# Three hand-overs between the stages of a two-layer kernel, put in another order

## The chip, the cores and the metric

The kernel runs on one core of a Trainium2 chip. The metric is the device time of one execution in microseconds (us), lower is better. It is one program for the whole model: tower, first attention, first feed-forward stage, second attention, second feed-forward stage.

## The reference, cut to what matters

```python
h = tower(x, ...)                                        # (64, 256, 64): 16384 tokens of 64 floats
h = h + attn0(layernorm(h), w_qkv, w_proj, b_proj, rel_bias)   # windows of 64, 8 heads of 8
h = h + ffn0(layernorm(h), ...)
h = h + attn1(layernorm(h), qkv_w, qkv_b, proj_w, proj_b, rpb_table)   # windows of 256
h = h + ffn1(h, ...)                                     # top 2 of 8 experts

def ffn0(x, ...):
    feat = mean(x, axis=0)                               # over the 64 sequences
    w = softmax(feat @ Wr + br)                          # gates: 8 experts, one set per position
    h = relu(bn1(einsum('bfd,edh->bfeh', x, W1) + b1))
    h = relu(bn2(einsum('bfeh,ehk->bfek', h, W2) + b2))
    y = einsum('bfeh,ehd->bfed', h, Wo) + bo
    return einsum('bfed,fe->bfd', y, w)
```

The gates of ffn0 need the mean over all sequences, so they can be worked out only once the first attention has ended.

## The kernel before

Each stage gives each engine a list of instructions; the engines meet through semaphores, and an engine's queue is in order, so an instruction that waits holds all behind it.

**The order inside an attention.** `in_turn` (L618) walks a counter k; in step k it issues every stage of an engine's list `ORDER0` or `ORDER1` for the pair `k + ahead`. A pair is 512 tokens, 32 pairs in each attention. `in_order` also takes extra work (`beside`) to be issued at the end of a given step. For one pair the path is: load (POOL issues the DMA), `stats` and `moments` (DVE), `norm` (POOL: subtract L1270, power L1274, multiply L1278), `turn` (PE, L1543), copy (ACT), `project` (PE, L1551), `part0` (ACT), `rest` (DVE, L1358), `mid` (ACT), `lo` (POOL, L1287), `spread` to and `fetch` from DRAM (SP, L1228 and L1243), scores `S0` (PE, L1583).

**Tower to first attention.** After the barrier POOL clears `feat4` and the four `kst` (L1324), and then begins its list, whose first item is the load of pair 0 (L1263). DVE clears five `va` (L1438, L1442), cuts the bias into parts (L1447 on), and begins its list. The folding of the later stages' weights lies in the list as extra work: PE `later.turned` (L1910 on) after step 0, DVE `later.columns` (L1923 on) after its first step, POOL `later.powers` (L1941) after step 2, DVE `later.scales` (L1951 on) after step 3, PE `later.products` after step 1, DVE `later.folded` after step 4.

**First attention to ffn0.** `ffn0` works on 16 blocks of 1024 tokens and 4 expert pairs p in each. At its start PE does `att.turn_bias` (L1132), `turn(0)` (L2244, which waits for the load, DVE's moments and POOL's norm of block 0), then all of `gate.tensor` (L2042, L2046, L2052, L2058), then `first(0, 0)` (L2255). DVE does its half of the gates after `stats`, `moments` of block 0 and `att.bias_turned`.

**ffn0 to second attention.** The generators `steps` give out the second attention's stages one by one; `advance(ahead, n)` issues n of them inside ffn0's loop, `drain` the rest afterwards. Before, in block 15: PE one at each p and one after (`turn` 0, `project` 0, `v` 0, `turn` 1, `project` 1), ACT 1, 1, 2, 1 (`copy_turned` 0, `part0` 0, `mid` 0 and `copy_v` 0, `copy_turned` 1), DVE `rest(0)` at p = 1 and `stats`, `moments` of pair 1 at p = 2, SP five (three `spread`, two `fetch`) behind the store of block 14 and ahead of that of block 15; POOL's `lo(0)` comes in `drain`.

Of the kernel before, what the change touches and what calls it, by code (L numbers as in the profile page):

```python
# [669 lines left out]
def attention1(nc, ctx, sem, K, A, slots, h_in, h_out, ps, given):  # L670
# [312 lines left out]
    def tensor(pe):  # L983
# [8 lines left out]

        def turn(p):
            pe.wait_ge(sem("xn"), p + 1)
            front_bank_free()
            for s in range(2):
                last = nc.tensor.transpose(fb[:, s * P:(s + 1) * P],
                                           xn[p % 2][:, 2 * s:2 * s + 2, :].rearrange("p q e -> p (q e)"),
                                           K.ident[:, :])
            last.then_inc(sem("xT_ps"), 1)  # L1000
# [160 lines left out]
def attention0(nc, K, A, slots, h_in, h_out, feat, later):  # L1161
# [8 lines left out]

    T, Z = 4, 2
    W = 64
    NTP = T * P
    NPR = NTOK // NTP
# [3 lines left out]
    with ExitStack() as ctx:  # L1180
# [36 lines left out]
        with nc.Block() as block:  # L1217
# [40 lines left out]
            def _(pool):  # L1258
# [61 lines left out]

                nc.gpsimd.memset(feat4[:, :, :], 0.0).then_inc(sem("feat0"), 1)
                pool.wait_ge(sem("feat0"), 1)
                for u in range(4):
                    nc.gpsimd.memset(kst[u][:, :, :], 1.0).then_inc(sem("ones"), 1)  # L1324
                in_order(ORDER0["POOL"], {"load": load, "norm": norm, "lo": low, "keep": keep, "insert": insert,
                                          "tally": tally}, NPR, {2: lambda: later.powers(pool)})
                pool.wait_ge(sem("feat"), NPR)
                nc.gpsimd.tensor_tensor(feat[:, :, :], feat4[:, 0:2, :], feat4[:, 2:4, :], ALU.add)

# [1 line left out]
            def _(dve):  # L1331
# [102 lines left out]
                    nc.vector.tensor_scalar(trs[u][:, 0, :], tmv[u][:, :, 1], EPS, None, ALU.add) \  # L1434
                        .then_inc(sem("tvar"), 1)

                for u in range(5):
                    nc.vector.memset(va[u][:, :, :, :, :], 0.0).then_inc(sem("pad"), 1)  # L1438
                dve.wait_ge(sem("pad"), 5)
                for u in range(5):  # L1440
                    for x in range(2):
                        nc.vector.memset(va[u][half[x], :, :, :, 16 * x:16 * x + 1], 1.0).then_inc(sem("pad"), 1)  # L1442
                link = Chain(dve, sem("bias"))
                for k, full in enumerate((A.biasS, A.biasT)):
                    if all(ON_DVE[k]):
# [13 lines left out]
                          "finish": finish, "tstats": tally_stats, "tmoments": tally_moments}  # L1459
                for z in range(Z):  # L1460
                    stages[f"M{z}"], stages[f"A{z}"] = maxima(z), add_bias(z)
                in_order(ORDER0["DVE"], stages, NPR, {2: lambda: later.columns(dve, tchunk), 3: lambda: later.scales(dve),
                                                   4: lambda: later.folded(dve, tchunk)})

            @block.scalar
# [63 lines left out]
            def _(pe):  # L1529
# [139 lines left out]
                          "V0": values(0), "V1": values(1), "O2": turn_values, "O4": turn_out, "O6": output}  # L1669
                for z in range(Z):  # L1670
                    stages[f"S{z}"], stages[f"T{z}"] = scores(z), weights(z)
                in_order(ORDER0["PE"], stages, NPR, {0: lambda: later.turned(pe, tchunk), 1: lambda: later.products(pe, tchunk)})


def attention_sets(nc, ctx, K):
# [321 lines left out]
def ffn0_gate(nc, ctx, sem, K, F, W, ps):  # L1997

    def sb(n, shape):
        return ctx.enter_context(nc.sbuf_tensor("fg_" + n, shape, F32))  # L2000

    featT = sb("featT", [V, 2, P])
    lg, st = sb("lg", [P, 2, NE]), sb("st", [P, 2, 2])
    gw, gwT = sb("gw", [P, 2, NE]), sb("gwT", [NE, 2, P])
    half = [slice(q * V, (q + 1) * V) for q in range(2)]
    wide, back = ps.wide[2], ps.back

    def vector(dve):
# [12 lines left out]
        dve.wait_ge(sem("lge"), 1)  # L2021
        step(nc.vector.tensor_reduce(st[:, 0, :], lg[:, :, :], AX.X, ALU.add))
        step(nc.vector.reciprocal(st[:, 1, :], st[:, 0, :]))
        step(nc.vector.tensor_tensor(gw[:, :, :], lg[:, :, :],
                                     st[:, 1, :].unsqueeze(2).broadcast_to([P, 2, NE]), ALU.mult))
        dve.sem_inc(sem("gw"), 1)
        dve.wait_ge(sem("gwp"), 1)
        step(nc.vector.tensor_copy(gwT[:, :, :].rearrange("p q n -> p (q n)"), back[0:NE, 0:2 * P]))
        for c in range(2):
            step(nc.vector.tensor_copy(F.gate[:, 4 * c:4 * c + 4, :].rearrange("p e n -> p (e n)"), wide[:, c, :]))  # L2030
        dve.sem_inc(sem("gwT"), 1)
        dve.wait_ge(sem("corrp"), 1)
        step(nc.vector.tensor_copy(F.corr[:, :, :].rearrange("p q n -> p (q n)"), wide[:, 0, 0:2 * V]))
        dve.sem_inc(sem("corr"), 1)

    def scalar(act):
        act.wait_ge(sem("lg"), 1)
        nc.scalar.activation(lg[:, :, :], lg[:, :, :], ACT.Exp).then_inc(sem("lge"), 1)

    def tensor(pe):  # L2040
        for q in range(2):
            last = nc.tensor.transpose(back[0:V, q * P:(q + 1) * P], F.feat[:, q, :], K.ident[:, :])  # L2042
        last.then_inc(sem("featp"), 1)
        pe.wait_ge(sem("featT"), 1)
        for q in range(2):
            last = nc.tensor.matmul(wide[:, 0, q * NE:(q + 1) * NE], featT[:, q, :], W.wr[:, :], start=True, stop=True)  # L2046
        last.then_inc(sem("lgp"), 1)
        pe.wait_ge(sem("gw"), 1)
# [6 lines left out]
        last.then_inc(sem("gwp"), 1)  # L2055
        pe.wait_ge(sem("gwT"), 1)
# [8 lines left out]
    me.vector, me.scalar, me.tensor, me.corr_kept = vector, scalar, tensor, corr_kept  # L2065
    return me


def ffn0(nc, sem, K, F, B, h_in, h_out, ps, gate):
# [11 lines left out]
    def sync(sp, ahead):  # L2081
        for b in range(4):
            sp.dma_start(hin[b][:, :, :], hi_v[b]).then_inc(sem(f"hin{b}"), 16)
        for b in range(NBLK):
            if b + 4 < NBLK:
                sp.wait_ge(sem("kept"), b + 1)
                sp.wait_ge(sem("centred"), b + 1)
                sp.dma_start(hin[b % 4][:, :, :], hi_v[b + 4]).then_inc(sem(f"hin{b % 4}"), 16)
            if b == NBLK - 1:
                advance(ahead, 5)  # L2090
            sp.wait_ge(sem("hout"), b + 1)
            sp.dma_start(ho_v[b], hout[b % 2][:, :, :]).then_inc(sem(f"stored{b % 2}"), 16)

    def gpsimd(pool, att, ahead):
# [30 lines left out]
        for b in range(NBLK):  # L2125
# [2 lines left out]
                norm(b + 2)  # L2128
            if b < 3:
                att.ones(pool, b)  # L2130
            if b == NBLK - 3:
                advance(ahead, 2)
            if b == NBLK - 2:
                advance(ahead, 1)

    def vector(dve, att, ahead):
        def stats(b, part):
# [31 lines left out]
        def finish(b):  # L2169
# [3 lines left out]
            if b >= 2:  # L2173
# [2 lines left out]
                                    hres[u][:, :, :].rearrange("p t e -> p (t e)"), ALU.add) \  # L2176
                .then_inc(sem("hout"), 1)

        for b in range(2):
            stats(b, 0)  # L2180
            stats(b, 1)
            moments(b)
            if b == 0:
                att.bias_turned(dve)
                gate.vector(dve)
        for b in range(NBLK):
            for p in range(NPAIR):
                gates(b, p)
# [9 lines left out]
                    att.bias_parts(dve)  # L2198
                if p == 3 and b == 6:
                    att.bias_stacks(dve)  # L2200
                if p == 1 and b == NBLK - 2:
                    advance(ahead, 2)
                if p == 1 and b == NBLK - 1:
                    advance(ahead, 1)
                if p == 2 and b == NBLK - 1:
                    advance(ahead, 2)
        finish(NBLK - 1)

    def scalar(act, ahead):
# [11 lines left out]
        def gather(b):  # L2221
            act.wait_ge(sem("yT_ps"), b + 1)
            nc.scalar.copy(yT[:, :].rearrange("p (q n) -> p q n", q=2), py[:, :, 0:256]).then_inc(sem("yT"), 1)

        turned(0)
        gate.scalar(act)
        for b in range(NBLK):
            for p in range(NPAIR):
                relu(b, p)
# [1 line left out]
                    gather(b - 1)  # L2231
                if p == 2 and b + 1 < NBLK:
                    turned(b + 1)
                if b == NBLK - 1:
                    advance(ahead, (1, 1, 2, 1)[p])
        gather(NBLK - 1)

    def tensor(pe, att, ahead):
# [48 lines left out]
        def tail(b):  # L2287
# [7 lines left out]
                        yT[:, q * 256 + s * P:q * 256 + (s + 1) * P], K.ident[:, :])  # L2295
            last.then_inc(sem("y_ps"), 1)

        att.turn_bias(pe)
        turn(0)
        gate.tensor(pe)  # L2300
        first(0, 0)
        for b in range(NBLK):
            for p in range(NPAIR):
# [10 lines left out]
                    turn(b + 1)  # L2314
                if p == 2 and b >= 1:
                    tail(b - 1)
                if b == NBLK - 1:
                    advance(ahead, 1)
        third(NBLK - 1, NPAIR - 1)
        advance(ahead, 1)  # L2320
        tail(NBLK - 1)

    me = Consts()
# [369 lines left out]
def last_three(nc, K, A1, F, G, W, slots, h1, h2, h3, h_out):  # L2693

    with ExitStack() as ctx:
# [13 lines left out]
        def tail_read(eng):  # L2709
            eng.wait_ge(s0("hout"), NBLK)  # L2710

        after0.load, after0.back_bank = pair_stored, tail_read

        def block_stored(eng, b):
            for u in range(4):
# [105 lines left out]
```

## Time and profile before

| what | value |
|---|---|
| median of 3 runs | 2046.52 us (2045.16 to 2054.61) |
| the profiled execution | 2041.95 us, of which the span 2039.8 us |
| mean granted TensorE clock | 0.916 |
| busy: PE, DVE, ACT, POOL | 82%, 70%, 46%, 38% of the span |

The span runs from the first to the last instruction; 2.15 us lie around it. A share of busy time is a mean over five stages with different limits, so it tells little about a change at the seams. The three seams lie at about 340, 781 and 1037 us.

### The profile page before, as it was taken

The numbers are of one execution on the slowest core, as the hardware profiler recorded it, in microseconds if no ns is written. First come the engines' busy times: TensorE is split into PE (matmuls) and PEld (weight loads), VectorE is DVE, ScalarE is ACT, GpSimd is POOL, SyncE is SP. The second block draws the span as 40 slices with busy tenths as digits, with TensorE's granted clock in tenths as the row PEclk, the third lists the DMA queues.
The fourth block names the chain that finished last, engine by engine and source line by source line (L and its number), as shares of the span: only waits on it lengthen the run. The fifth ranks groups of instructions, "written<-read, shape, count | busy, mean of one in ns | idle before, by whom it ended". The sixth has DMA issues, their size and how long they took to land.

```text
span 2039.8 us, 47087 instructions
## 1 busy us (share of the span) xinstructions
PE 1665.3 (82%) x18662; PEld 827.6 (41%) x18662; DVE 1418.8 (70%) x3463; ACT 931.2 (46%) x1331; POOL 777.8 (38%) x1017
## 2 busy tenths in 40 slices
PE   2866695577877784989959999999998789999997
PEld 1533364355555552434324444444444322222222
DVE  3454477578888763666569999999998356666554
ACT  0043410244444441545426777777666444444443
POOL 0033324467777752433334444444332122222220
PEclk9877797599999986999968999999999789999999
DMA  3000001455555531111133333333334000000000
GB/s 71 1 0 0 0 37 52 119 150 163 167 158 172 152 95 31 32 32 43 32 112 91 111 111 111 111 111 111 110 105 113 9 14 22 21 21 22 21 16 16
DMA packets 166633, 146.15 MB, mean 72 GB/s; under 512 B 92127, under 2 KB 145554, under 8 KB 166418
## 3 DMA queue, kind: packets, MB, share of 16 engines
q1 hardware_dynamic: 152724, 132.47, 22.8%
q0 software_dynamic: 9216, 9.50, 1.8%
q8 instruction: 146, 2.39, 0.5%
q10 hardware_dynamic: 4478, 1.22, 0.3%
q14 instruction: 69, 0.57, 0.1%
HBM read 70.72 MB, written 71.31 MB: 70 GB/s over the span
## 4 chain that ended last, share of the span: by engine, by line
PE 39%; DVE 13%; DMA 3%; issue 3%; ACT 1%; POOL 1%; SPq 1%; DVEq 0%; POOLq 0%
PE wide L2598 6%; PE back L2625 6%; DVE a_mx L882 5%; PE back L1097 4%; PE wide L2255 3%; PE wide L2267 3%; DMA a_qst<-slots 3%; PE wide L2280 3%; PE wide L1062 2%; PE wide L2608 2%; DVE wide L879 2%; PE wide L1030 1%; DVE a_m L895 1%; PE wide L1070 1%; DVE f_act L2481 1%
## 5 line engine op out<-in xcount | busy, mean ns | idle before, releaser
L882 DVE TENSOR_REDUCE a_mx<-wide 128x4 f32<-128x1024 f32 x256 | 309.7, 1219 | 13.8 <-PE wide L1030 9.4
L965 ACT ACTIVATE a_pr<-wide 128x1024 f32<-128x1024 f32 x256 | 261.9, 1023 | 109.3 <-PE wide L1077 66.6
L2481 DVE TENSOR_TENSOR f_act<-f_act,wide 128x1024 f32<-128x1024 f32 x128 | 156.0, 1219 | 126.1 <-ACT f_act L2540 103.8
L2540 ACT ACTIVATE f_act<-wide,w_f1b 128x1024 f32<-128x1024 f32 x128 | 139.4, 1115 | 62.6 <-PE wide L2598 62.5
L790 POOL TENSOR_TENSOR a_parts<-a_rest,a_parts 128x512 bf16<-128x512 f32 x32 | 36.8, 1151 | 318.1 <-ACT a_parts L939 318.1
L1097 PE MATMUL back<-a_pr,a_va 128*32 128x256 f32 x2048 | 146.6, 407 | 5.8 <-DVE a_hout L915 5.8
L2163 DVE SCALAR_TENSOR_TENSOR f_act<-wide,f_nt,f_gate 128x512 f32<-128x512 f32 x128 | 90.2, 746 | 82.6 <-PE wide L2267 82.6
L2598 PE MATMUL wide<-f_xT,w_f1w 64*128 64x512 f32 x512 | 146.1, 647 | 0.0
L2625 PE MATMUL back<-f_act,w_f1w 128*64 128x512 f32 x512 | 138.1, 618 | 0.4 <-DVE f_act L2481 0.4
L1030 PE MATMUL wide<-a_kst,a_qst 48*128 48x256 bf16 x1024 | 104.0, 284 | 41.9 <-DMA a_qst<-slots 28.0
L2217 ACT ACTIVATE f_act<-wide,f_t,f_s 128x512 f32<-128x512 f32 x128 | 92.6, 774 | 79.9 <-PE wide L2255 79.9
L1062 PE MATMUL wide<-a_qst,a_kst 50*128 50x256 bf16 x1024 | 103.1, 280 | 6.5 <-ACT a_pr L965 4.8
L2398 POOL TENSOR_SCALAR f_v<-f_v 128x8 f32<-128x8 f32 x32 | 6.3, 196 | 248.6 <-ACT f_v L2530 247.2
L879 DVE TENSOR_TENSOR wide<-wide,a_biasS 128x512 f32<-128x512 f32 x128 | 88.4, 690 | 9.9 <-PE wide L1030 9.8
L436 POOL TENSOR_TENSOR gel<-gel 128x496 f32<-128x496 f32 (+1 forms) x24 | 32.1, 1340 | 154.3 <-DVE gel L455 153.3
L804 POOL DMA_DIRECT2D a_qst<-a_mT x128 | 71.4, 562 | 32.8 <-ACT a_mT L955 30.7
L1367 DVE TENSOR_TENSOR a_s<-a_s,a_biasS 128x1024 f32<-128x1024 f32 x64 | 78.3, 1223 | 6.2 <-PE a_s L1583 6.2
L1097 PEld LDWEIGHTS back<-a_pr,a_va 128*32 128x32 f32 x2048 | 58.3, 113 | 59.4 <-issue 40.9
L1370 DVE TENSOR_REDUCE a_mx<-a_s 128x16 f32<-128x1024 f32 x64 | 78.4, 1225 | 2.2
L2267 PE MATMUL wide<-f_act,f_w 64*64 64x512 f32 x512 | 72.3, 635 | 8.6 <-DVE f_act L2163 6.8
L2255 PE MATMUL wide<-f_xT,f_w 64*128 64x512 f32 x256 | 74.8, 662 | 5.5 <-ACT f_act L2217 5.5
L1573 PE MATMUL a_t<-a_bias,a_twice 128*64 128x512 bf16 x512 | 75.3, 420 | 3.2 <-ACT a_pr L1510 3.1
(418 smaller groups left out, 3602.0 us busy)
## 6 DMA issues: line engine op xcount, KB each, us to landing
slots<-a_parts SPq DMA_DIRECT2D x128, 192.0 KB, 4.0
a_kst<-slots SPq DMA_DIRECT2D x128, 192.0 KB
a_qst<-slots SPq DMA_DIRECT2D x128, 192.0 KB
slots<-a_parts SPq DMA_DIRECT2D x128, 128.0 KB, 2.9
slots<-a_parts SPq DMA_DIRECT2D x128, 64.0 KB, 2.9
f_hin<-h_attn SPq DMA_DIRECT2D x32, 256.0 KB, 3.2
h_tower<-lg SPq DMA_DIRECT2D x16, 256.0 KB, 2.0
a_hin<-h_tower POOLq DMA_DIRECT2D x32, 128.0 KB, 5.4
```

What stands on the lines that cost most here:

```text
L879: nc.vector.tensor_tensor(blk, blk, A.biasS[:, 4 * c:4 * c + 4, :], ALU.add) \
L882: nc.vector.tensor_reduce(mx[g % 2][:, t, :, 2 * c:2 * c + 2], f, AX.X, ALU.max) \
L965: nc.scalar.activation(pr[g % 2][:, s, :, :].rearrange("p h n -> p (h n)"), banks(tchunk), ACT.Exp).then_inc(sem("p"), 1)
L1030: last = nc.tensor.matmul(chunk[n % 2][:, q, a * NU:(a + 1) * NU], qst[p % 3][rows, 2 * c + a, b:b + P], kst[p % 3][rows, 2 * c + a, toks(g)],
L1062: last = nc.tensor.matmul(tchunk[:, q, a * NU:(a + 1) * NU], kst[p % 3][rows, 2 * c + a, b:b + P], qst[p % 3][rows, 2 * c + a, toks(g)], s ...
L1097: last = nc.tensor.matmul(ob[32 * j:32 * j + 32, c * NU:(c + 1) * NU], va[p % 4][:, 2 * (g % 2) + t, h, :], pr[g % 2][:, 2 * t + c, j, :], ...
L2255: last = nc.tensor.matmul(pl1[:, q, :], F.w1[half[q], 2 * p:2 * p + 2, :].rearrange("p e h -> p (e h)"), xT[b % 2][half[q], :], start=True ...
L2267: last = nc.tensor.matmul(pl2[half[q], s, :], F.w2[half[s], p, :], h1[p % 2][half[s], q, :], start=True, stop=True, tile_position=(64 * s, ...
L2481: nc.vector.tensor_tensor(act2[e % 2][:, :, :], act1[e % 2][:, :, :], pg[:, :, :], ALU.mult) \
L2540: nc.scalar.activation(act1[e % 2][:, :, :].rearrange("p q n -> p (q n)"), ph[e % 2][:, :, :].rearrange("p q n -> p (q n)"), ACT.Gelu, bia ...
L2598: last = nc.tensor.matmul(ph[e % 2][:, q, :], w1[half[q], e, :], xT[b % 2][half[q], :], start=True, stop=True, tile_position=(64 * q, 0))
L2625: last = nc.tensor.matmul(py[half[q], :], w2[:, e, :], act2[e % 2][:, q, :], start=False, stop=e == NE - 1, tile_position=(0, 64 * q))
```

## The change

- Tower to attention 0: POOL issues the loads of pairs 0 to 2 before it clears `kst`; PE's `later.turned` and DVE's `later.columns` come before the lists; the clearing of `va` moves behind DVE's first step; `later.powers` moves from step 2 to step 1.
- Attention 0 to ffn0: the gates' code is cut in pieces; the mean, the logits and the softmax stand ahead of `turn_bias` and `turn(0)`, the spreading of the gates between `turn_bias` and `turn(0)`, the correction behind `turn(0)`.
- ffn0 to attention 1: most stages are issued a block or half a block sooner; `lo(0)`, `load(2)` and `norm(1)` move into block 15, `part0(1)` too. `turn(0)` of the attention gets one more wait, for ffn0's last use of the shared bank.

```diff
@@ attention0, POOL
+                for p in range(AHEAD):            # AHEAD = 3
+                    load(p)
                 for u in range(4):
                     nc.gpsimd.memset(kst[u][:, :, :], 1.0).then_inc(sem("ones"), 1)
-                in_order(ORDER0["POOL"], {"load": load, ...}, NPR, {2: lambda: later.powers(pool)})
+                in_order(ORDER0["POOL"], {"load": load_rest, ...}, NPR, {1: lambda: later.powers(pool)})
@@ attention0, DVE (pads() is the clearing of va, which stood ahead of the bias parts)
-                in_order(ORDER0["DVE"], stages, NPR, {2: lambda: later.columns(dve, tchunk), 3: ...scales, 4: ...folded})
+                later.columns(dve, tchunk)
+                in_order(ORDER0["DVE"], stages, NPR, {2: pads, 3: ...scales, 4: ...folded})
@@ attention0, PE
-                in_order(ORDER0["PE"], stages, NPR, {0: lambda: later.turned(pe, tchunk), 1: ...products})
+                later.turned(pe, tchunk)
+                in_order(ORDER0["PE"], stages, NPR, {1: ...products})
@@ ffn0, SP
+            if b == NBLK - 2:
+                advance(ahead, 3)
             if b == NBLK - 1:
-                advance(ahead, 5)
+                advance(ahead, 2)
@@ ffn0, POOL
+            if b == NBLK - 4:
+                advance(ahead, 2)
             if b == NBLK - 3:
-                advance(ahead, 2)
-            if b == NBLK - 2:
                 advance(ahead, 1)
+            if b == NBLK - 1:
+                advance(ahead, 3)
@@ ffn0, DVE
+        gate.vector(dve)
         for b in range(2):
             stats(b, 0); stats(b, 1); moments(b)
             if b == 0:
                 att.bias_turned(dve)
-                gate.vector(dve)
+                gate.vector_spread(dve)
...
-                if p == 1 and b == NBLK - 2:
+                if p == 1 and b == NBLK - 3:
                     advance(ahead, 2)
-                if p == 1 and b == NBLK - 1:
-                    advance(ahead, 1)
-                if p == 2 and b == NBLK - 1:
-                    advance(ahead, 2)
+                if p == 3 and b == NBLK - 2:
+                    advance(ahead, 3)
@@ ffn0, ACT
+        gate.scalar(act)
         turned(0)
-        gate.scalar(act)
...
-                if b == NBLK - 1:
-                    advance(ahead, (1, 1, 2, 1)[p])
+                if b >= NBLK - 2:
+                    advance(ahead, ((0, 0, 1, 1), (2, 0, 1, 1))[b - NBLK + 2][p])
@@ ffn0, PE
+        gate.tensor(pe)
         att.turn_bias(pe)
+        gate.tensor_spread(pe)
         turn(0)
-        gate.tensor(pe)
+        gate.tensor_corr(pe)
         first(0, 0)
...
-                if b == NBLK - 1:
-                    advance(ahead, 1)
+                if b >= NBLK - 2:
+                    advance(ahead, ((0, 0, 1, 1), (1, 0, 1, 1))[b - NBLK + 2][p])
         third(NBLK - 1, NPAIR - 1)
-        advance(ahead, 1)
         tail(NBLK - 1)
@@ attention1, PE, turn(p)
+            if p == 0:
+                given.front_bank(pe)              # waits for f0 "xT" >= NBLK
```

## Rows read from the trace of the kernel before

**Rows 1.** The page, the span in 40 slices of 51 us.
```profile
PEclk9877797599999986999968999999999789999999
```

**Rows 2.** Timeline 340 to 352: start us, length us, engine, line, operation [idle before].
```profile
340.01 0.91 DVE L1438 MEMSET a_va<- 128x1024 f32 x1 [3.77 <-PEq L39]
340.09 7.04 POOL L1324 MEMSET a_kst<- 128x2048 bf16 x4
...
346.93 0.25 DVE L1447 CAST a_parted<-a_biasT 128x64 bf16<-128x64 f32 x1
347.09 1.76 POOL L1263 DMA_DIRECT2D a_hin<-h_tower  x2
...
349.94 0.61 DVE L1336 BATCH_NORM_STATS2 a_stat<-a_hin 128x6 f32<-128x64 f32 x4 [0.47 <-DMA a_hin<-h_tower]
...
351.05 0.61 POOL L1270 TENSOR_TENSOR a_xn<-a_hin,a_mv 128x256 f32<-128x256 f32 x1 [2.21 <-DVE a_mv L1345]
```

**Rows 3.** Timeline 353 to 387, the first two pairs of attention 0.
```profile
353.41 0.69 PE L1543 MATMUL a_f<-ident,a_xn 128*128 128x128 f32 x2 [22.62 <-POOL a_xn L1278]
...
356.56 0.29 PE L1910 MATMUL a_t<-ident,w_rows 20*128 20x20 f32 x1
356.67 0.69 ACT L1476 ACTIVATE a_parts<-a_f,a_qkb 128x512 bf16<-128x512 f32 x1 [2.16 <-PE a_f L1551]
...
361.28 0.18 DVE L1923 COPY w_col<-a_t 128x20 f32<-128x20 f32 x1 [10.11 <-PE a_t L1916]
...
364.29 0.59 DVE L1336 BATCH_NORM_STATS2 a_stat<-a_hin 128x6 f32<-128x64 f32 x4
...
365.41 0.74 DVE L1358 SCALAR_TENSOR_TENSOR a_rest<-a_f,a_qkb,a_parts 128x512 f32<-128x512 f32 x1
...
366.88 1.15 POOL L1287 TENSOR_TENSOR a_parts<-a_rest,a_parts 128x512 bf16<-128x512 f32 x1 [13.53 <-ACT a_parts L1481]
...
373.73 0.16 DVE L1951 TENSOR_TENSOR f_s<-w_sc,w_col 128x4 f32<-128x4 f32 x1 [7.58 <-POOL w_sc L1943]
...
380.42 0.74 DVE L1358 SCALAR_TENSOR_TENSOR a_rest<-a_f,a_qkb,a_parts 128x512 f32<-128x512 f32 x1
...
386.99 0.64 PE L1583 MATMUL a_s<-a_kst,a_qst 48*64 48x64 bf16 x32
```

**Rows 4.** Timeline 781 to 805, the start of ffn0.
```profile
781.12 1.94 PE L1132 MATMUL wide<-ident,a_biasS 128*128 128x128 f32 x8 [11.60 <-PEq L39]
...
791.44 1.12 PE L2244 MATMUL front<-ident,f_xn 128*128 128x128 f32 x4 [8.38 <-POOL f_xn L2109]
792.35 0.63 PE L2042 MATMUL back<-ident,f_feat 128*64 128x128 f32 x2
...
796.22 3.27 PE L2052 MATMUL wide<-ident,fg_gw 128*64 128x128 f32 x16 [1.66 <-DVEq L2026]
...
801.83 0.41 DVE L2028 COPY fg_gwT<-back 8x256 f32<-8x256 f32 x1 [5.72 <-PE back L2054]
...
804.39 1.13 PE L2255 MATMUL wide<-f_xT,f_w 64*128 64x512 f32 x4
```

**Rows 5.** Timeline 1017 to 1045, block 15 of ffn0 and the first scores.
```profile
1017.64 1.13 PE L2255 MATMUL wide<-f_xT,f_w 64*128 64x512 f32 x4 [1.81 <-ACT f_act L2217]
...
1023.83 1.73 PE L2255 MATMUL wide<-f_xT,f_w 64*128 64x512 f32 x4 [2.12 <-ACT f_act L2217]
...
1031.34 1.09 PE L2267 MATMUL wide<-f_act,f_w 64*64 64x512 f32 x8 [1.82 <-ACT f_act L2217]
...
1035.95 0.60 PE L2293 MATMUL back<-ident,f_yT 128*128 128x128 f32 x4
...
1037.53 1.44 SPq L745 DMA_DIRECT2D a_qst<-slots  x2
...
1044.83 1.03 PE L1030 MATMUL wide<-a_kst,a_qst 48*128 48x256 bf16 x8 [6.12 <-DMA a_qst<-slots]
```

**Rows 6.** A stretch of attention 0: us, busy PE, PEld, DVE, ACT, POOL, clock, DMA share, GB/s.
```profile
410.00:420.00 10.00, 8.54 (x238) 5.61 (x232) 6.63 (x18) 5.54 (x11) 6.05 (x8) 1.00 0.56 171
```

More of the change, by code:

```diff
@@ L1161, in attention0 @@
 def attention0(nc, K, A, slots, h_in, h_out, feat, later):
-    T, Z = 4, 2
+    T, Z, AHEAD = 4, 2, 3
     W = 64
@@ L1322, in _, with load_rest @@
                 pool.wait_ge(sem("feat0"), 1)
+                for p in range(AHEAD):
+                    load(p)
                 for u in range(4):
                     nc.gpsimd.memset(kst[u][:, :, :], 1.0).then_inc(sem("ones"), 1)
-                in_order(ORDER0["POOL"], {"load": load, "norm": norm, "lo": low, "keep": keep, "insert": insert,
-                                          "tally": tally}, NPR, {2: lambda: later.powers(pool)})
+                def load_rest(p):
+                    if p >= AHEAD:
+                        load(p)
+                in_order(ORDER0["POOL"], {"load": load_rest, "norm": norm, "lo": low, "keep": keep, "insert": insert,
+                                          "tally": tally}, NPR, {1: lambda: later.powers(pool)})
                 pool.wait_ge(sem("feat"), NPR)
@@ L1435, in tally_moments @@
                         .then_inc(sem("tvar"), 1)
[L1437 to L1442, printed above, removed]
                 link = Chain(dve, sem("bias"))
@@ L1461, in _, with pads @@
                     stages[f"M{z}"], stages[f"A{z}"] = maxima(z), add_bias(z)
-                in_order(ORDER0["DVE"], stages, NPR, {2: lambda: later.columns(dve, tchunk), 3: lambda: later.scales(dve),
+                def pads():
+                    for u in range(5):
+                        nc.vector.memset(va[u][:, :, :, :, :], 0.0).then_inc(sem("pad"), 1)
+                    dve.wait_ge(sem("pad"), 5)
+                    for u in range(5):
+                        for x in range(2):
+                            nc.vector.memset(va[u][half[x], :, :, :, 16 * x:16 * x + 1], 1.0).then_inc(sem("pad"), 1)
+                later.columns(dve, tchunk)
+                in_order(ORDER0["DVE"], stages, NPR, {2: pads, 3: lambda: later.scales(dve),
                                                    4: lambda: later.folded(dve, tchunk)})
@@ L1671, in _ @@
                     stages[f"S{z}"], stages[f"T{z}"] = scores(z), weights(z)
-                in_order(ORDER0["PE"], stages, NPR, {0: lambda: later.turned(pe, tchunk), 1: lambda: later.products(pe, tchunk)})
+                later.turned(pe, tchunk)
+                in_order(ORDER0["PE"], stages, NPR, {1: lambda: later.products(pe, tchunk)})
 def attention_sets(nc, ctx, K):
@@ L2026, in vector, with vector_spread @@
         dve.sem_inc(sem("gw"), 1)
+    def vector_spread(dve):
+        step = Chain(dve, sem("dve"), 7)
         dve.wait_ge(sem("gwp"), 1)
@@ L2047, in tensor, with tensor_spread @@
         last.then_inc(sem("lgp"), 1)
+    def tensor_spread(pe):
         pe.wait_ge(sem("gw"), 1)
@@ L2055, in tensor, with tensor_corr @@
         last.then_inc(sem("gwp"), 1)
+    def tensor_corr(pe):
         pe.wait_ge(sem("gwT"), 1)
@@ L2064, in ffn0_gate @@
     me = Consts()
-    me.vector, me.scalar, me.tensor, me.corr_kept = vector, scalar, tensor, corr_kept
+    me.vector, me.vector_spread, me.scalar = vector, vector_spread, scalar
+    me.tensor, me.tensor_spread, me.tensor_corr, me.corr_kept = tensor, tensor_spread, tensor_corr, corr_kept
     return me
@@ L2710, in tail_read, with last_turned @@
             eng.wait_ge(s0("hout"), NBLK)
-        after0.load, after0.back_bank = pair_stored, tail_read
+        def last_turned(eng):
+            eng.wait_ge(s0("xT"), NBLK)
+        after0.load, after0.back_bank, after0.front_bank = pair_stored, tail_read, last_turned
         def block_stored(eng, b):
```

## The prediction

> **What bounds the kernel now.** I read the page's slices first, then the timeline at each of the three seams. In the row of the granted clock [rows 1] the reader is to see dips at slices 7 and 8 (306 to 408 us), 16 (765 to 816), 21 and 22 (1020 to 1122); a fourth at 32 belongs to ffn1, which is not touched. Each lies where one stage ends and the next fills its pipeline. The change touches only these places, so what it is worth must be read there, from the wait that ends last.
>
> At the first seam POOL clears `kst` for 7.04 us before it issues a load, and DVE clears `va` from 340.01 to 346.93 meanwhile [rows 2]. The first normalised pair reaches PE at 353.41. Then the folding stands in the way: `rest(0)` runs at 365.41 though PE had its product at 356, because DVE was held by `columns`, whose first instruction waited 10.11 us for PE; and `rest(1)` runs at 380.42, because DVE waited 7.58 us for POOL's powers and then did `scales` ahead of it (380.42 - 373.73 = 6.7 us, less 1.1 for `stats` and `moments` of pair 2: 5.6) [rows 3]. At the second seam a serial chain of small steps separates `turn(0)` at 791.44 from the first real matmul at 804.39 [rows 4]. At the third, ffn0's last transposes are at 1035.95 and the scores start at 1044.83, after an idle 6.12 us that the fetch of q from DRAM ended [rows 5].
>
> The profiled execution took 2041.95 us with a span of 2039.8. The median of the runs is 2046.52, 4.57 above it. I work the gain out within the span and take it from the median, since plain runs are what will be measured.
>
> **Seam 1, step by step.** Times are those of the profile before. The three loads are 0.88 us each (1.76 for two) and go to 340.1 to 342.7; from issue to first use before was 349.94 - 347.09 = 2.85 us [rows 2], so pair 0 is there by 343. POOL then clears until 342.7 + 7.04 = 349.8. PE does `turned` at once: 361.28 - 356.56 = 4.7 us, until 344.7. DVE does the bias parts (346.93 to 349.5, 2.6 us) beside it, then `columns`, 364.29 - 361.28 = 3.0 us, until 347.8, then `stats` and `moments` of pair 0, 351.05 - 349.94 = 1.1 us, until 348.9. So `norm(0)` waits for POOL's clearing, starts at 349.8 instead of 351.05, and PE's `turn(0)` comes at 352.1: only 1.3 us won here, and the early loads by themselves bring no more, since the clearing now stands between them and the norm.
>
> The larger gain is behind that. `turn(0)`, the copy, `project(0)` and `part0(0)` took from 353.41 to 357.36, so they end at 356.1. DVE clears `va` from 349.0, 6.9 us, until 355.9, does `stats` and `moments` of pair 1 (1.2) and `rest(0)` at about 357.4: 8.0 earlier than 365.41. `lo(0)` was 1.47 after `rest(0)` (366.88) and took 1.15, now until 360.0. No load stands behind it, so `norm(1)` (353.41 - 351.05 = 2.36 us) ends at 362.4. From `turn(0)` at 353.41 to the end of `part0(0)` at 357.36 were 4.0 us; the same for pair 1 gives 366.35. DVE is free by then: the powers are done at about 354.7, so `scales` runs at 358.2 to 363.8 without its 7.58 us wait, and `stats(2)`, `moments(2)` end at 364.9. `rest(1)` is at 366.35 instead of 380.42: 14.1 earlier [rows 3]. From there the order and the partners are those of before: `lo(1)`, `load(3)`, `norm(2)`, `turn(2)`, and the first scores, at 386.99 before, at 372.9. `products` (378 to 381 before) lies on PE from 365.6 to 368.6, after `project(1)` and ahead of `v(1)`, 1.4 late for `v(1)`, which has 3 us to spare before `turn(2)`. The fetch of pair 0 is issued by about 366.4 and has 6.5 us to land; the q fetch of the third seam landed 5.9 us after its issue (1038.97 to 1044.83) in a busy DMA stretch [rows 5], so it is just covered.
>
> The list of pairs is a ring: `rest`, `mid`, `lo`, `load`, landing, `stats`, maxima, `rest`. All of it starts 14.1 sooner, so the lead stays. **Seam 1: -14.1 us.** Bounds: -1.3, if only `norm(0)`'s gain survives; -17, if fetch and clearing both shrink.
>
> A rule of the Trainium skill speaks against this seam: "SBUF — State Buffer", section "Who interferes with whom", says that a VectorE copy or cast in a two-port mode holds the port pair that GpSimd needs, for its DMA descriptors too, so the loads and the clearing would be held by the bias parts and `columns`. By it, as an estimate, the worst would be 2.6 + 3.0 = 5.6 us on `norm(0)`, of which 1.3 is slack; the seam would bring -9.8. The trace has two loads beside the same bias parts at 0.88 us each, against that rule [rows 2].
>
> **Seam 2.** The gates' first part no longer waits for block 0. From its first transposes at 792.35 to the spreading at 796.22 it took 3.87 us [rows 4]. It starts at 781.12 and ends at 785.0. `turn_bias` (1.94) fits into its waits, until about 785.3. The spreading took 796.22 to 801.8, 5.6 us, the first half of it at the low clock (3.27 for 16 pieces; the other 16 need 1.96); wholly at the low clock 6.5. It ends at 790.9 to 791.8. `turn(0)` cannot start before 791.44, as before, since its norm depends on the load alone; so the spreading costs it at most 0.4. DVE copies the gates meanwhile: from 801.83 to the first matmul at 804.39 were 2.6 us, copy and correction. So `first(0, 0)` comes at 791.8 + 2.6 = 794.4, and by the other branch `turn(0)` 1.12, copy 0.6: 793.6. The gates decide. **Seam 2: -10.0 us.** Bounds: -10.8 (the turn's branch alone) to -8.5 (everything at the low clock, the gates' matmuls too). If ACT's or DVE's queue order held a step back, the places are `bias_turned` (1.28 us) and `stats(1)`; both lie in PE's spreading.
>
> **Seam 3.** The attention's early stages stall ffn0: after `turn` 0, `project` 0 and `v` 0 PE stood 1.81, 2.12 and 1.82 us, each time for ACT, whose `relu` was queued behind a copy of the attention [rows 5]. Before, this happened at three places of block 15. After the change `turn(1)` stands ahead of the last `relu` as well, a fourth place. `project(1)` stands ahead of the last `third` instead of behind it, and `part0(1)` ahead of the last gather. So ffn0's `tail`, at 1035.95 before, comes at about 1037.0: 1.8 for the stall, less 0.8, the slow stretch at 1023.83 (1.73 us for what took 1.13 at 1017.64) that I count half. Then the last `finish`, `rest(1)` and `v(1)` follow: from 1035.95 to 1038.7 before, so until 1039.8. The fetch of pair 0 is no longer behind all that: its spreads go out as soon as `lo(0)` is done in block 15, and the two fetches follow the store of block 14, issued to about 1034.2 instead of 1038.97; with the same 5.9 us they are there at 1040.1. Scores at 1040.2 instead of 1044.83: -4.6. From 1045 on DVE is the busy engine and the lead stays. If the clock drops as before, or for longer with four stalls, 1.7 goes back. I take the value between. **Seam 3: -3.5 us.** Bounds: -6.1 (scores right after `v(1)` and no new stall) to +9: blocks 14 and 15 wholly at 1.73/1.13 of their time cost 26 x 0.53 = 13.8, less 4.6.
>
> The new wait in the attention's `turn(0)` is for ffn0's copy of block 15's turn, on ACT one `relu` earlier; behind it on PE is all of ffn0, but the copy is some 3 us old by then. Cost 0. POOL's and SP's moved DMAs are few (two fetches, a load) and SP's store of block 15 waits behind none of them longer than before.
>
> **The sum.** -14.1 - 10.0 - 3.5 = -27.6. From the profiled execution: 2014.3. From the median: 2046.5 - 27.6 = 2018.9, and I say 2018.
>
> **The rivals.**
> (a) *Half of seam 1 is taken back*: POOL or DMA meets the new order late (fetch of pair 0 not landed, DVE's clearing in the way), and the lead falls to the 8.0 us of pair 0. For it: that fetch has 0.6 us to spare. Against it: `rest(1)` does not depend on the fetch. Time 2046.5 - 8.0 - 13.5 = 2025.
> (b) *Seam 3 costs*: more and earlier stalls put PE at the low clock in blocks 14 and 15. For it: the low stretch at 1023.83 came after two stalls; slices 21 and 22 show it low once the stage has been broken off [rows 1]. Its price is up to +9, so the time is 2046.5 - 24.1 + 5 = 2027 in the middle, 2031 at the end.
> (c) *Slower*: attention 0 starts and PE's clock stays low. PE needs 1.73/1.13 as long at the low clock; a pair lasts about 12 us ((775 - 387)/32) and PE is busy 8.54 of 10 us at the full clock [rows 6], so its work of 10.2 us becomes 15.7, and a pair costs some 3 us more. From about ten pairs on this eats the whole gain, and at 16 pairs the time is 2046.5 - 27.6 + 48 = 2067. For it: slices 7 and 8 show the clock low until the pipeline is full [rows 1]. Against it: the same filling follows, only sooner.
> (d) *It does not do what it says*: a lead at a seam vanishes in the steady part. If both leads but a few us of one go, 24 of the 27.6 are lost and the time is about 2043. Against it: each stage starts with an empty pipeline and is a ring.
>
> **How the numbers follow.** Forecast 0.68 (its own range 2011 to 2024), (a) 0.10, (b) 0.14, (c) 0.02, (d) 0.06. The range 2010 to 2028 holds the forecast, (a), and most of (b). A measurement tells 0.5%, some 10 us, from no change. Faster by more than that (under 2036): 0.68 + 0.10 + 0.14 = 0.92; slower 0.02; within 0.06.
>
> **What would show it.** Right: first scores of attention 0 about 14 us sooner and `rest(1)` right behind `part0(1)`; `norm(0)` sooner by hardly more than 1 us; no DVE wait for POOL's powers. ffn0's first matmul some 13 us after its first instruction instead of 23. In blocks 14 and 15 four PE waits for ACT of about 2 us, ffn0's last transposes 1 us later against its first matmul, scores 3 to 5 us after them instead of 8.9. Wrong: a PE wait for the fetch at the first scores, or a low clock in blocks 14 and 15. The prediction fails if the lead of `rest(1)` is not found again at the end of attention 0.

## The result and the profile after

The changed kernel took **2024.68 us** (median of 4 runs, 2022.84 to 2027.61) against 2046.14 for the kernel before on the same chip (4 runs, 2045.16 to 2054.61): a ratio of 0.9907, 95% interval 0.9882 to 0.9932, so 19 us by the ratio and 21.5 by the medians. Predicted were 27.6 us and 2018; the time lies inside the range of 2010 to 2028, but not in the forecast's own range of 2011 to 2024. The profiled execution took 2024.31 us, with a span of 2022.3 (before 2041.95 and 2039.8).

The page's row of the granted clock, as [rows 1], after:

```profile
PEclk9867797599999997999969999999999889999999
```

Slice 16, with the second seam, rises from 6 to 7, and slice 22, behind the third, from 8 to 9. Slices 7 and 8, where the first seam lies, stand at 7 and 5 as before; what happened there must be read in the timeline. Slices 3 and 32, where nothing was changed, move by one as well, so a step of one tells little by itself.

**Seam 1.** The timeline of the changed kernel, as [rows 2, 3]: start, length, engine, line, operation, and the idle time before with what ended it.

```profile
340.44 2.50 POOL L1265 DMA_DIRECT2D a_hin<-h_tower  x3 [0.30 <-POOL a_feat L1323]
...
341.16 0.25 DVE L1455 COPY a_bias<-a_parted 64x64 bf16<-64x64 bf16 x1
341.44 8.59 DVE L1456 COPY a_bias<-a_parted 64x64 bf16<-64x64 bf16 x1
342.94 7.06 POOL L1328 MEMSET a_kst<- 128x2048 bf16 x4
...
350.81 0.18 DVE L1937 COPY w_col<-a_t 128x20 f32<-128x20 f32 x1
...
353.83 0.59 DVE L1345 BATCH_NORM_STATS2 a_stat<-a_hin 128x6 f32<-128x64 f32 x4
...
354.92 0.61 POOL L1272 TENSOR_TENSOR a_xn<-a_hin,a_mv 128x256 f32<-128x256 f32 x1 [4.92 <-DVE a_mv L1354]
...
363.24 0.74 DVE L1367 SCALAR_TENSOR_TENSOR a_rest<-a_f,a_qkb,a_parts 128x512 f32<-128x512 f32 x1
...
372.17 0.74 DVE L1367 SCALAR_TENSOR_TENSOR a_rest<-a_f,a_qkb,a_parts 128x512 f32<-128x512 f32 x1
...
374.74 1.00 POOL L1265 DMA_DIRECT2D a_hin<-h_tower  x1
...
378.73 0.64 PE L1596 MATMUL a_s<-a_kst,a_qst 48*64 48x64 bf16 x32
380.34 0.61 DVE L1345 BATCH_NORM_STATS2 a_stat<-a_hin 128x6 f32<-128x64 f32 x4 [4.93 <-DMA a_hin<-h_tower]
```

Two rows stand out. One copy of 64 x 64 elements is held for 8.59 us and ends as POOL's fourth clearing ends (342.94 + 7.06 = 350.0). And the statistics of pair 3 wait until 380.34 for a load issued at 374.74. The rows of POOL are rough in this profile: the copy is recorded as begun 1.5 us ahead of the first clearing.

**Seam 2.** PE of the changed kernel at the start of ffn0, as [rows 4]:

```profile
783.48 0.61 PE L2059 MATMUL back<-ident,f_feat 128*64 128x128 f32 x2 [12.11 <-PEq L39]
784.65 1.02 PE L2063 MATMUL wide<-w_wr,fg_featT 64*128 64x8 f32 x4 [0.56 <-DVEq L2027]
785.60 1.97 PE L1134 MATMUL wide<-ident,a_biasS 128*128 128x128 f32 x8
787.50 3.22 PE L2071 MATMUL wide<-ident,fg_gw 128*64 128x128 f32 x16
...
793.12 0.66 PE L2269 MATMUL front<-ident,f_xn 128*128 128x128 f32 x4
795.03 0.65 PE L2079 MATMUL wide<-w_cb,fg_gwT 8*128 8x64 f32 x4 [1.25 <-DVEq L2048]
795.61 1.13 PE L2280 MATMUL wide<-f_xT,f_w 64*128 64x512 f32 x4
```

The first real matmul comes 12.13 us after PE's first instruction of the stage, instead of 23.27.

**Seam 3.** PE and SP of the changed kernel in blocks 14 and 15, as [rows 5]:

```profile
1002.89 1.13 PE L2280 MATMUL wide<-f_xT,f_w 64*128 64x512 f32 x4 [1.90 <-ACT f_act L2242]
1009.08 1.13 PE L2280 MATMUL wide<-f_xT,f_w 64*128 64x512 f32 x4 [2.12 <-ACT f_act L2242]
1014.55 1.29 PE L2280 MATMUL wide<-f_xT,f_w 64*128 64x512 f32 x4 [1.82 <-ACT f_act L2242]
1015.77 1.98 PE L2292 MATMUL wide<-f_act,f_w 64*64 64x512 f32 x8
1017.54 1.67 PE L2305 MATMUL wide<-f_act,f_wo 64*64 64x256 f32 x16
...
1024.76 1.09 PE L2292 MATMUL wide<-f_act,f_w 64*64 64x512 f32 x8 [1.81 <-ACT f_act L2242]
...
1025.61 1.44 SPq L745 DMA_DIRECT2D a_qst<-slots  x2
...
1029.50 0.66 PE L2318 MATMUL back<-ident,f_yT 128*128 128x128 f32 x4 [0.70 <-ACT f_yT L2248]
1031.60 0.71 PE L1014 MATMUL front<-a_wv,a_xT 128*128 128x128 f32 x4 [1.44 <-DVE a_rest L867]
1032.29 0.91 PE L1032 MATMUL wide<-a_kst,a_qst 48*128 48x256 bf16 x8
```

The fetch of q is issued 6.7 us ahead of the scores, which now follow `v(1)` with no wait. Four waits for ACT stand where there were three.

The 17.5 us between the two profiled executions add up by place (us; "ffn0" from its first real matmul to the second attention's first scores):

| stretch | before | after | difference |
|---|---|---|---|
| start to the first scores | 386.99 | 378.73 | -8.3 |
| attention 0 from there | 394.1 | 404.7 | +10.6 |
| ffn0's first instruction to first real matmul | 23.27 | 12.13 | -11.1 |
| ffn0 | 240.44 | 236.68 | -3.8 |
| attention 1 | 574.6 | 569.2 | -5.4 |
| ffn1 | 420.4 | 420.8 | +0.4 |

Rows two and five are as large as a seam. How much of them is the change's, only more kernels can tell.

### The profile page after: what moved, and what is told of

Read it like the earlier page. It is cut to its first block, busy times and chain, and to the rows that moved or that the text cites. A ratio compares the mean times of both kernels' runs of the same rounds, so it can differ in the third digit from the quotient of the medians.

```text
span 2022.3 us, 47088 instructions
## 1 busy us (share of the span) xinstructions
PE 1659.4 (82%) x18662; PEld 824.8 (41%) x18662; DVE 1426.8 (71%) x3463; ACT 931.6 (46%) x1331; POOL 778.5 (38%) x1017
## 4 chain that ended last, share of the span: by engine, by line
PE 39%; DVE 15%; issue 3%; DMA 2%; ACT 1%; POOL 1%; SPq 0%; DVEq 0%; POOLq 0%
PE wide L2624 6%; DVE a_mx L882 6%; PE back L2651 6%; PE back L1099 4%; PE wide L2292 3%; PE wide L2280 3%; PE wide L2305 3%; DVE wide L879 2%; PE wide L2634 2%; PE wide L1064 2%; DMA a_qst<-slots 2%; DVE a_m L895 2%; PE wide L1032 1%; PE wide L1072 1%; PE back L1112 1%
## 5 line engine op out<-in xcount | busy, mean ns | idle before, releaser
L790 POOL TENSOR_TENSOR a_parts<-a_rest,a_parts 128x512 bf16<-128x512 f32 x32 | 36.8, 1151 | 319.5 <-ACT a_parts L939 319.5
L1099 PE MATMUL back<-a_pr,a_va 128*32 128x256 f32 x2048 | 142.1, 396 | 6.6 <-DVE a_hout L915 6.5
L804 POOL DMA_DIRECT2D a_qst<-a_mT x128 | 71.4, 563 | 27.6 <-ACT a_mT L955 25.8
```

Of the source, the lines that this page charges most:

```text
L1099: last = nc.tensor.matmul(ob[32 * j:32 * j + 32, c * NU:(c + 1) * NU], va[p % 4][:, 2 * (g % 2) + t, h, :], pr[g % 2][:, 2 * t + c, j, :], ...
```

## The experiments

Eleven runs were made, in three groups, each group on one chip beside the kernel before: s1, s2, s3 and lockb (its median there 2048.21 us); s23, fix, fix4 and clr (2046.48); kload, aft and fixb (2049.4).

**One seam at a time.** s1, s2 and s3 are the kernel before with only the diff's hunks of that seam; s23 has seams 2 and 3.

> Seam 1 alone (attention 0's start), the rest as before. Theory R (ring): the first scores come 8.3 us sooner (378.7), but the lead is spent before the end of attention 0, because the loads now land among the fetches and spreads of the pair before and because the clock drops again while the pipeline fills; total within 3 us of before. Rival K: the loss seen in the profile is the scatter of attention 0's pairs from run to run, and the seam brings its 8 us in the median.

> Seam 2 alone (start of ffn0). Both theories: first matmul of ffn0 12.1 us after ffn0's first instruction instead of 23.3, and 11 us less in total, since ffn0 is bound by PE and starts empty.

> Seam 3 alone (ffn0 to attention 1). If attention 1 keeps a lead: 3.8 us less to its first scores and 4 to 9 us less in total, the larger value if the 5.4 us that attention 1 was shorter in the changed kernel belong to the change. If they are scatter: 4 us.

> Seams 2 and 3 without seam 1. Theory R: as fast as the changed kernel within 3 us, about 2024. Rival K (seam 1 is worth its 8 us): about 2032.

| kernel | median, us | ratio [95%] | us by the ratio |
|---|---|---|---|
| s1 | 2041.73 | 0.9967 [0.9948, 0.9985] | -6.8 (-3.1 to -10.6) |
| s2 | 2034.25 | 0.9931 [0.9912, 0.9950] | -14.1 (-10.2 to -18.0) |
| s3 | 2043.34 | 0.9978 [0.9960, 0.9996] | -4.5 (-0.8 to -8.2) |
| s23 | 2029.25 | 0.9926 [0.9896, 0.9955] | -15.1 (-9.2 to -21.3) |

Each seam is a gain of its own; seam 2 is the largest. The three add up to 25.4 us, more than the 19 of the whole change, but the intervals are wide enough for both. Seam 1 brings half or less of its 14.1: 6.8 alone, which theory R (within 3 us) does not allow and rival K (8 us) does; with the other two in place only about 4 (0.9907 against 0.9926, on different chips), which lies between R and K. s2's first matmul comes after 12.3 us, as expected, and its time gains a little more than the 11. s3 comes out at the lower of its two values, the one for scatter in attention 1.

**What held the copy.** In lockb the kernel before has DVE's bias parts ahead of the clearing of `va`, so that they lie beside POOL's clearings with no other part of the change:

```
-  for u in range(5): nc.vector.memset(va[u]...)   # ahead of the bias parts
   link = Chain(dve, sem("bias"))
   ...
+  for u in range(5): nc.vector.memset(va[u]...)   # behind them
```

> The kernel before, only that DVE does the bias parts ahead of clearing va, so that its bf16 copy from the parts meets POOL's four clearings of kst. Theory P (shared port): the copy, 0.48 us before, lasts until the last clearing has ended, about 6 us. Rival (a late semaphore or something else of the changed order): the copy takes 0.2 to 0.5 us as before, since loads and columns are where they were.

It took 2050.18 us in its one run, so its time tells nothing; its timeline does (POOL's clearings, then DVE):

```profile
340.42 7.15 POOL L1324 MEMSET a_kst<- 128x2048 bf16 x4
...
340.71 1.57 DVE L1443 CAST a_parted<-a_brest 128x64 bf16<-128x64 f32 x1
342.31 0.23 DVE L1444 TENSOR_TENSOR a_parted<-a_brest,a_parted 128x64 bf16<-128x64 f32 x1
342.61 0.11 DVE L1445 MEMSET a_bias<- 128x64 uint32 x1
342.76 1.29 DVE L1446 COPY a_bias<-a_parted 64x64 bf16<-64x64 bf16 x1
344.08 1.74 DVE L1447 COPY a_bias<-a_parted 64x64 bf16<-64x64 bf16 x1
345.86 1.75 DVE L1448 COPY a_bias<-a_parted 64x64 bf16<-64x64 bf16 x1
```

Copies and casts are held; the `TENSOR_TENSOR` and the `MEMSET` between them are not (0.23, 0.11). So the rival's 0.2 to 0.5 us did not come, but theory P missed the size too (6 us for one copy): each copy is held for at most one clearing (7.15 / 4 = 1.79 us) and gets in between two of them, where in the changed kernel one copy sat out all four. kload asks what made that difference. It is the changed kernel with one exchange:

```
-                for p in range(AHEAD):
-                    load(p)
                 for u in range(4):
                     nc.gpsimd.memset(kst[u][:, :, :], 1.0).then_inc(sem("ones"), 1)
+                for p in range(AHEAD):
+                    load(p)
```

> The changed kernel with POOL's three first loads put back behind the four clearings of kst; everything else of the three seams as changed. It asks what held DVE's copy of 64x64 (L1456) for 8.59 us. Theory P, a copy is held by the clearing that runs beside it and gets in between two of them: the bias copies take 1.3 to 1.8 us each as in lockb, columns starts at about 347.4 instead of 350.8, norm(0) at 351.5 instead of 354.9, the first scores about 3 us sooner than in the changed kernel (375.5), the time 3 us below it. Theory Q, a waiting copy gets in only when POOL's whole queue of issues and clearings has run dry: one copy is held until POOL's last load issue (about 349.7), columns starts at 350.5, norm(0) at about 354.6, and nothing changes beside the changed kernel.

```profile
339.42 7.15 POOL L1326 MEMSET a_kst<- 128x2048 bf16 x4
...
341.76 1.29 DVE L1455 COPY a_bias<-a_parted 64x64 bf16<-64x64 bf16 x1
343.08 1.74 DVE L1456 COPY a_bias<-a_parted 64x64 bf16<-64x64 bf16 x1
344.86 1.74 DVE L1457 COPY a_bias<-a_parted 64x64 bf16<-64x64 bf16 x1
...
347.17 0.18 DVE L1937 COPY w_col<-a_t 128x20 f32<-128x20 f32 x1
```

Theory P holds at the place: each copy is held for at most one clearing, `columns` begins at 347.17, and the first scores come at 375.17 (375.5 expected; 378.73 and 378.80 in the two profiles of the changed kernel). Here 0.8 us of that is not the order's: the stage itself began that much sooner. Counted from POOL's first instruction of the stage (its clearing of `feat4`), the scores come after 36.1 us instead of 38.9, so the early loads cost 2.8 us more than they gave. In the time these 2.8 us are not found: 2028.98 us, ratio 0.9900 [0.9873, 0.9928], beside 2027.33 and 0.9896 for the changed kernel on the same chip. Intervals of 5 us can hide them; its attention 0 was also the longest of all (409.7 us).

Why a copy gets in between two clearings in one order and not in the other stays open. The load issues alone do not hold it: the next kernel has the same copy beside the same three issues, with no clearing behind them, and it takes 0.18 us.

**The clearing taken off POOL.** In fix ACT fills `kst`, ahead of its list, and POOL's clearing is gone; the rest is the changed kernel:

```
-                for u in range(4):
-                    nc.gpsimd.memset(kst[u][:, :, :], 1.0).then_inc(sem("ones"), 1)
...
+                for u in range(4):
+                    nc.scalar.activation(kst[u][:, :, :].rearrange("p a n -> p (a n)"),
+                                         K.onesD[:, 0:1].broadcast_to([P, NA * NTP]), ACT.Copy, scale=float(D)) \
+                        .then_inc(sem("ones"), 1)
```

> The changed kernel, with kst filled by ACT (activation with scale) instead of POOL. Theory P: DVE's copy takes 0.2 us again, rest(0) and rest(1) come 6 and 5 us sooner, first scores near 373. Theory R: the total is nevertheless within 3 us of the changed kernel. Rival K: 5 us less in total.

Its timeline:

```profile
340.40 7.30 ACT L1536 ACTIVATE a_kst<-onesD 128x2048 bf16<-128x2048 f32 x4 [69.34 <-PEq L39]
341.00 2.51 POOL L1265 DMA_DIRECT2D a_hin<-h_tower  x3 [0.30 <-POOL a_feat L1323]
...
342.00 0.18 DVE L1454 COPY a_bias<-a_parted 64x64 bf16<-64x64 bf16 x1
...
345.11 0.18 DVE L1939 COPY w_col<-a_t 128x20 f32<-128x20 f32 x1 [2.14 <-PE a_t L1932]
...
349.22 0.61 POOL L1272 TENSOR_TENSOR a_xn<-a_hin,a_mv 128x256 f32<-128x256 f32 x1 [5.72 <-DVE a_mv L1352]
...
357.55 0.74 DVE L1365 SCALAR_TENSOR_TENSOR a_rest<-a_f,a_qkb,a_parts 128x512 f32<-128x512 f32 x1
...
366.47 0.74 DVE L1365 SCALAR_TENSOR_TENSOR a_rest<-a_f,a_qkb,a_parts 128x512 f32<-128x512 f32 x1
```

These are the predicted instants: `rest(0)` 357.4, `rest(1)` 366.35, and the first scores at 373.04 where 372.9 was worked out. The time is 2015.41 us, ratio 0.9874 [0.9840, 0.9909], some 7 us better than the changed kernel's 0.9907 on another chip (theory R: within 3). The two intervals overlap, so the comparison was made again on one chip. The same kernel is fixb there, and the changed kernel, unaltered, is aft:

> The changed kernel again, unaltered, beside its variants on the same chip. Its ratio to the kernel before should be 0.9907 with its interval of 0.9882 to 0.9932, some 19 us; the copy at L1456 should be held again for 8.5 us, and the first scores stand at 378 to 379.

> The changed kernel with kst filled by ACT instead of POOL, unaltered from the run fix, now on one chip with the changed kernel. If the port hold is worth what the step sum says (rest(1) 5.7 us sooner: 372.17 to 366.47), it is 5 to 6 us faster than the changed kernel; if its 9 us of before came partly from the scatter of attention 0, the rest goes here.

aft: 2027.33 us, ratio 0.9896 [0.9869, 0.9923], the copy held for 8.59 again. fixb: 2019.17 us, ratio 0.9862 [0.9832, 0.9892]; first scores 372.38. The medians differ by 8.2 us, the ratios by 7.0, where 5 to 6 were expected. The two intervals overlap here as well, so the size is loose and a difference of 3 is not excluded: four of fixb's six times lie below all six of aft's. Surer is the place: counted from the stage's start the first scores come after 32.7 us in fix and in fixb, after 38.9 and 38.8 in the changed kernel, 6.2 sooner. This version beats the kernel before in both runs.

**The clearing later on POOL.** clr leaves it there, behind `norm(0)` and the powers:

```
-                                          "tally": tally}, NPR, {1: lambda: later.powers(pool)})
+                                          "tally": tally}, NPR, {1: lambda: (later.powers(pool), clear())})
```

> The changed kernel, with POOL clearing kst after norm(0) and the powers. Theory P: no DVE copy is held before columns; norm(0) at about 349, but lo(0) and DVE's scales now meet the clearing (354 to 361), so rest(1) is 3 to 4 us sooner than in the changed kernel, not 5.

It took 2015.96 us in its one run. DVE and POOL of clr:

```profile
352.07 7.04 POOL L1330 MEMSET a_kst<- 128x2048 bf16 x4
...
355.51 3.63 DVE L1361 TENSOR_SCALAR a_rstd<-a_mv 128x4 f32<-128x4 f32 x1
355.59 3.55 DVE L1369 SCALAR_TENSOR_TENSOR a_rest<-a_f,a_qkb,a_parts 128x512 f32<-128x512 f32 x1
356.25 2.89 DVE L1967 TENSOR_TENSOR f_s<-w_sc,w_col 128x4 f32<-128x4 f32 x1
```

The hold only moves: a `TENSOR_SCALAR` of 4 elements per partition is held until the last clearing ends (359.11), and `rest(0)` ends with it. Here the waiting instruction sat out two whole clearings (3.63 us) with no load issue directly ahead of them. The first scores are at 373.92, which is 35.5 us after the stage's start: 3.4 sooner than in the changed kernel, as expected for `rest(1)` (3 to 4), and 2.8 later than with ACT filling `kst`.

**Load 3 ahead as well.** fix4 is fix with `AHEAD = 4`, against the wait for pair 3 seen above.

> As the one with ACT filling kst, and the load of pair 3 ahead of all as well (AHEAD = 4). Theory R: DVE's wait of 4.9 us for the load at stats(3) is gone and the next pair waits instead, because load(4) has the same neighbours; total within 2 us of the kernel with AHEAD = 3. If the landing of load(3) is what costs the lead: some 3 us less.

2016.2 us, ratio 0.9863 [0.9835, 0.9892]: the same as fix, as theory R has it. From `rest(1)` to `rest(2)` it takes 9.5 us instead of 11.0, to `rest(3)` 12.6 instead of 11.6, and load 4 lands 6.4 us after its issue instead of 5.5: the wait moves on by a pair.

**Attention 0 over all kernels.** The three stretches of its 13 profiles, us:

| | first scores | to the first `a_hout` | first to last `a_hout` |
|---|---|---|---|
| seam 1 as before (before, s2, s3, s23, lockb) | 385.9 to 392.4 | 29.6, 33.1, 30.3, 33.1, 30.8: mean 31.4 | 353.0, 350.8, 362.4, 357.6, 355.4: mean 355.8 |
| seam 1 changed (after, aft, s1, kload, fix, fixb, fix4, clr) | 372.4 to 378.8 | 35.7, 36.8, 35.9, 37.2, 34.5, 36.2, 34.1, 35.4: mean 35.7 | 356.9, 356.4, 356.2, 360.9, 352.5, 361.3, 352.7, 353.8: mean 356.3 |

The middle column separates the two groups without overlap: 4.4 us of the lead are given back before the first output. The last does not: the steady part scatters by 12 us between executions of the same instructions and knows nothing of the change. (`a_hout` is the attention's output tile, written once for each pair.)

The instants above are counted from the span's start, and the stage's own start wanders (338.4 to 341.7). Counted from that, the first output comes after 78.8 us on average with seam 1 as before (before, s2, s3, s23), 75.0 in the changed order (after, aft, s1), and 67.4 with ACT filling `kst` (fix, fixb, fix4). So the changed order leads by 3.8 us there, and ACT's version leads it by 7.6, which is about what the times say (4, and 7 to 8).

The granted clock by windows, before and after (us, busy PE, PEld, DVE, ACT, POOL, clock, DMA share, GB/s):

```profile
386.99:416.60 29.61, 22.55 (x503) 14.48 (x502) 21.39 (x46) 14.06 (x24) 16.08 (x22) 0.73 0.55 167
```

```profile
378.73:414.50 35.77, 24.98 (x503) 15.79 (x502) 21.81 (x52) 14.04 (x24) 16.27 (x22) 0.64 0.50 147
```

The same 503 matmuls cost 2.4 us more at 0.64 instead of 0.73, and 3.7 us more are idle.

## Why the prediction came out as it did

**Seam 1, the step that failed: "`columns` until 347.8 ... so `norm(0)` waits for POOL's clearing, starts at 349.8".** `columns` began at 350.81 instead of 344.7 and `norm(0)` at 354.92, 3.9 us later than before instead of 1.3 sooner. The reason I gave against the port rule was the two loads issued beside the bias parts before [rows 2]. They showed that load issues and copies get along (0.17 to 0.48 us for a copy there; the row of the longest stands below); nothing in those rows had a copy beside a *clearing*, because DVE's own clearing covered it until 346.93 and POOL's ended at 347.1.

```profile
348.37 0.48 DVE L1453 COPY a_bias<-a_parted 64x64 bf16<-64x64 bf16 x1
```

The Trainium skill, "SBUF — State Buffer", section "Who interferes with whom", has the rule that decides here: a VectorE copy, cast or tensor_scalar in a two-port mode and a GpSimd instruction lock each other out, whichever comes first holding the ports. The runs agree that they exclude each other (1.29 to 1.75 us for a copy beside a clearing in lockb and kload, 0.17 to 0.25 for the same copies in fix). By the same section of the Trainium skill the holder has the ports for its own whole instruction; 8.59 us, over all four clearings, and clr's 3.63, over two, are longer than that, and here the measurement decides. My worst case by that rule, -9.8, had POOL held by DVE; it went the other way round, DVE held by POOL. What was behind it kept its own times: `rest(1)` 372.17 instead of 366.35, first scores -8.3 instead of -14.1. With the clearing off POOL (fix) the worked instants of `rest(0)`, `rest(1)` and the first scores come true within 0.2 us, so the rest of the step was right (only `norm(0)`, no longer behind a clearing, comes 0.6 us sooner than worked out).

**"The list of pairs is a ring ... so the lead stays": wrong by 4.4 us.** The mean over the kernels gives 31.4 with the seam as before and 35.7 with it changed from the first scores to the first output. What the timeline shows is the landing of load 3, 2.9 us from issue to statistics before (383.18 to 386.09) and 5.6 after, and the low clock lasting longer. That fix4 only passes the wait on fits a ring limited by the landing of each load, but which of the two, landing or clock, sets the 4.4 was not isolated. Rival (a) had the right size (half of seam 1 taken back, 2025 us; 2024.68 came) and the wrong cause: no scores waited for pair 0's fetch. The sign that the prediction had set itself, the lead of `rest(1)` found again at the end of attention 0, is missing in the pair of profiles: `rest(1)` was 8.3 us ahead of before, and PE began ffn0 2.4 us behind it (783.48 against 781.12). s1's 6.8 us and the 3.8 at the first output say that a part of the lead lasts.

**Seam 2: right.** -10.0 worked out, -11.1 by the instants, with s2 at -11.0 by the same instants and -14.1 (-10.2 to -18.0) by its time. Over all profiles the stretch is 23.3 to 25.3 us in the four with the old order and 12.1 to 12.9 in the nine with the new. The "wholly at the low clock" case fell away halfway: the clock was 0.50 until 790.1 and 1.00 from there, so that `turn(0)` took 0.66 instead of 1.12 [rows 4] and the first matmul followed it at 2.5 us. The gates decided, as said.

**Seam 3: the size right, by the allowance.** The steps gave -4.6, and 1.1 was taken back for the clock, which made -3.5; it was -3.8 by the instants, and for s3 alone -2.6 by the instants and -4.5 (-0.8 to -8.2) by its time. ffn0's last transposes came 2.3 us later (233.89 after the first matmul, before 231.56), not 1.0. The four stalls of 1.81 to 2.12 came as named. What failed is the 0.8 that the prediction took off for a slow stretch half gone: its three groups of matmuls took 4.94 us (1.29, 1.98, 1.67), before 4.96 (1.73, 1.99, 1.24), so the stretch only moved. The second and third group before, then the stretch after (us, busy PE, PEld, DVE, ACT, POOL, clock, DMA share, GB/s):

```profile
1025.48 1.99 PE L2267 MATMUL wide<-f_act,f_w 64*64 64x512 f32 x8
1027.25 1.24 PE L2280 MATMUL wide<-f_act,f_wo 64*64 64x256 f32 x16
```

```profile
1015.40:1018.80 3.40, 3.40 (x22) 1.29 (x24) 0.97 (x2) 1.45 (x2) 0.00 (x0) 0.50 0.00 0
```

The scores followed the transposes by 2.8 us instead of 8.9 (2.7 to 3.8 in the nine profiles with this seam changed, mean 3.1), close to the 3.2 worked out. So the allowance covered the missed 1.3 us, which is luck. Rival (b) saw the slow stretch and overpriced it: the clock was back at 1018.8, in time for the rest of block 15.

**The sum.** Worked out -14.1 - 10.0 - 3.5 = -27.6. By the instants -8.3 + 4.4 - 11.1 - 3.8 = -18.8; measured 19 by the ratio (14 to 24). That the time lies inside the stated range is owed to seams 2 and 3 and to a range wide enough for rival (a); seam 1 was worth about half or less of what was worked out. The miss of 8.8 is 5.8 from the hold and 4.4 from the filling, less 1.4 from seams 2 and 3. Two remainders of the first table are left. Attention 0's +10.6 less 4.4 is scatter: the steady part has the same mean in both groups, so rivals (c) and (d) did not come, and the profiled execution before had the shortest attention 0 of all 13 (394.1 us), which is why taking the gain from the median was the right step. Attention 1's -5.4 is open: it took 571.2 to 576.3 us in the four profiles with seam 3 as before (mean 574.3) and 569.1 to 572.6 in the nine with it changed (mean 571.2). The groups overlap, but some 3 us may be a gain that the prediction did not have; no run isolates it, and s3's 4.5 us gives no sign of it.

## What to carry to other kernels

When a change puts a GpSimd operation beside VectorE copies, casts or tensor_scalars it was not beside before, price each such pair: a clearing of 1.8 us held a copy of 0.2 us for nearly all its length, and a row of four held one for 8.6. Initialisation at the seam of two stages belongs on an engine that is idle there and whose work holds nobody; here ACT, which brought 6 us at the first scores and 7 to 8 in the time. A lead won while a pipeline fills is worth what is left at its first output, so measure it there, from the stage's own start, over several executions, since a single pair of profiles had 4 us of scatter in the steady part behind it, and 13 profiles 12 us.

## What the runs showed of the hardware

- A VectorE copy held by GpSimd appears in the trace as one long instruction (8.59 us for 64 x 64 bf16), not as idle time with a releaser: the idle column shows nothing, and only a duration out of line with its like gives it away.
- A waiting instruction does not always get in between two GpSimd instructions. In lockb and kload it did each time (1.29, 1.74, 1.75 us). In after, s1 and aft it sat out all four clearings (8.59, 8.58, 8.59), and the three load issues ahead of them are not enough to explain that: in clr one sat out two clearings (3.63) with no load issue directly ahead, and in fix the same copy beside the same issues took 0.18. What decides it is open.
- ACT's fill of the four `kst` took 7.30 us and did not hold DVE's copies beside it (0.17 to 0.25 us in fix); POOL's clearing of them took 7.04.
- The same attention 0 from its first scores took between 394.1 and 409.7 us over 13 executions, of which the order at its start goes with 4.4.
